# Row copies by ScalarE and VectorE in place of every 16th group's gathers in a graph network kernel

### What is the reference?

```python
def layer0(x, src, dst, edge_attr):                 # then x = layernorm(x + layer0(...))
    msg = relu(concat([x[src], edge_attr]) @ W_msg + b_msg)
    summed = segment_sum(msg, dst, N)
    counts = segment_sum(ones(E), dst, N)
    h = concat([x, summed / maximum(counts, 1)[:, None]]) @ W_upd + b_upd
    return relu(layer_norm(h) * gamma + beta + x)

def layer1(x, src, dst):                            # then out = layernorm(x + layer1(...))
    h = gelu(layer_norm(x) * ln1_g + ln1_b)
    hW = h @ W_conv                                 # self loops are added to src and dst
    agg = segment_sum(hW[src] * (dinv[src] * dinv[dst])[:, None], dst, N)
    f = layer_norm(x + agg + b_conv) * ln2_g + ln2_b
    f = gelu(gelu(f @ W1 + b1) @ W2 + b2)
    return x + f
```

### Which lines change?

Layer 0 leaves a second copy of the nodes' rows in SBUF (`table_t`, feature by partition, node by column; its first row is at first the counter `row`). In layer 1 group 15, 31, ..., 383 (24 of 391) has no gather by Pool. Its 512 rows are copied column by column of `table_t` into `cols_t`, 32 in each of the 16 steps before: 14 by ACT, 18 by DVE. Each engine loads the node numbers of its rows into registers from `xs` and then makes one copy of 128 partitions x 1 element per row. After every 128 rows PE turns the column block into a PSUM bank (`own["bank"]`, shared with the first of the four banks of the node chain's matmul), and after four blocks ACT copies the bank into the group's buffer. SyncE loads the indices of a block again after each use.

```diff
+COLS = 4
+SPAN = PACE // COLS
+STEP_ROWS = P // SPAN
+ACT_ROWS = 14
+OWN_GROUPS = GROUPS // PACE
 
 
...
@@ -115,7 +120,7 @@
 
     lags = [lag for lag, _ in edge_stages] + [0]
     head = 2 * PACE
-    whole = (GROUPS - 1 + min(lags) - head) // PACE
+    whole = (GROUPS - 1 - PACE - head) // PACE
 
     def place(hop):
         return READY + 1 + (hop if hop < 0 else hop * SPREAD // HOPS)
...
@@ -186,7 +191,8 @@
 
 
         sums = sb("sums", [P, SUMS])
-        row = sb("row", [1, SUMS])
+        table_t = sb("table_t", [P, SUMS])
+        row = table_t[0:1, :]
         rel = sb("rel", [P, GROUPS, J])
         srci = sb("srci", [P, GROUPS, J], I32)
         least = sb("least", [P, GROUPS])
...
+                xs = sb(L + "xs", [1, COLS, P], I32, ph)
+                cols_t = sb(L + "cols_t", [P, 2, P], F32, ph)
+                xs_in = [sem(f"xs_in{c}") for c in range(COLS)]
+                filled_act, filled_dve, col_t = sem("filled_act"), sem("filled_dve"), sem("col_t")
+                turn_fill_act, turn_fill_dve = sem("turn_fill_act"), sem("turn_fill_dve")
+
+            def is_own(k):
+
+                return own is not None and k % PACE == PACE - 1 and k < OWN_GROUPS * PACE
+
+            def columns(k):
+
+                return J - COLS if is_own(k) else J
+
+            def landed(i, k):
+
+                def rows_by(n):
+                    return 16 * sum(columns(m) for m in range(n % SLOTS, n + 1, SLOTS))
+
+                if not is_loop(i):
+                    return rows_by(k)
+                return i * (rows_by(k + se.unroll) - rows_by(k)) + rows_by(k)
+
+            def own_group(i, k):
+
+                return i + k // PACE
+
             def gather(i, k):
+                if columns(k) == 0:
+                    return
                 s = k % SLOTS
                 if not se.first(i, k, SLOTS):
                     after(pool, turn_pool, got_used, se.done(i, k - SLOTS))
                 after(pool, turn_pool, idx_ok, se.done(i, k))
-                for j in range(J):
+                for j in range(columns(k)):
                     pool.indirect_dma_start(
                         out=got[:, s, j, :], out_offset=None, in_=table,
                         in_offset=bass.IndirectOffsetOnAxis(ap=idx[:, s, j:j + 1], axis=0)
...
@@ -538,7 +574,7 @@
             def gathers_end():
 
                 for s in range(SLOTS):
-                    pool.wait_ge(got_in[s], 16 * J * len(range(s, GROUPS, SLOTS)))
+                    pool.wait_ge(got_in[s], landed(0, max(range(s, GROUPS, SLOTS))))
                 nums = [s.num for s in got_in]
                 pool.dma_reset(range(min(nums), max(nums) + 1))
 
...
@@ -551,9 +587,74 @@
                 s = k % SLOTS
                 if not se.first(i, k, SLOTS):
 
-                    after(act, turn_act, got_in[s], se.landed(i, k - SLOTS, SLOTS, 16 * J))
+                    after(act, turn_act, got_in[s], landed(i, k - SLOTS))
                 act.copy(idx[:, s, :], srci[:, bass.ds(se.item(i, k), 1), :].rearrange("p a j -> p (a j)")
                          ).then_inc(idx_ok, 1)
+
+            def load_column(m, c):
+
+                first = (m * PACE + PACE - 1) * GROUP
+                at = src[bass.ds(first, GROUP)].rearrange("(a p j) -> j a p", a=1, j=J)[J - COLS + c]
+                with nc.allow_non_contiguous_dma("the indices of one column"):
+                    sp.dma_start(xs[:, c, :], at).then_inc(xs_in[c], 16)
+
+            def first_columns():
+                for c in range(COLS):
+                    load_column(0, c)
+
+            def next_column(i, k):
+
+                c, off = divmod(k % PACE, SPAN)
+                if off != SPAN - 1 or not is_loop(i) and k // PACE >= OWN_GROUPS - 1:
+                    return
+                m = own_group(i, k)
+                sp.wait_ge(filled_act, m * COLS + (c + 1))
+                sp.wait_ge(filled_dve, m * COLS + (c + 1))
+                load_column(m + 1, c)
+
+            def fill(eng, i, k):
+
+                if not is_loop(i) and k >= OWN_GROUPS * PACE:
+                    return
+                c, off = divmod(k % PACE, SPAN)
+                m = own_group(i, k)
+                lo, hi = ((0, ACT_ROWS), (ACT_ROWS, STEP_ROWS))[eng is dve]
+                first, last = off * STEP_ROWS + lo, off * STEP_ROWS + hi
+                if off == 0:
+                    turn = turn_fill_act if eng is act else turn_fill_dve
+                    after(eng, turn, xs_in[c], (m + 1) * 16)
+                    if is_loop(i) or k // PACE * COLS + c >= 2:
+                        after(eng, turn, col_t, m * COLS + (c - 1))
+                nodes = nc.values_load_multi_w_load_instructions(
+                    xs[0:1, c, first:last], engines=[eng.engine], min_val=0, max_val=N - 1,
+                    skip_runtime_bounds_check_because="the indices are those of nodes")[1]
+                for r, node in zip(range(first, last), nodes):
+                    to, row_of = cols_t[:, c % 2, r:r + 1], table_t[:, bass.ds(node, 1)]
+                    copied = act.copy(to, row_of) if eng is act else dve.tensor_copy(to, row_of)
+                if off == SPAN - 1:
+                    copied.then_inc(filled_act if eng is act else filled_dve, 1)
+
+            def turn_column(i, k):
+
+                c, off = divmod(k % PACE, SPAN)
+                if off != SPAN - 1 or not is_loop(i) and k >= OWN_GROUPS * PACE:
+                    return
+                m = own_group(i, k)
+                pe.wait_ge(filled_act, m * COLS + (c + 1))
+                pe.wait_ge(filled_dve, m * COLS + (c + 1))
+                if c == 0 and (is_loop(i) or k >= PACE):
+                    pe.wait_ge(own["gelu"], m * J)
+                    pe.wait_ge(own["put"], m)
+                pe.transpose(own["bank"][:, c, :], cols_t[:, c % 2, :], ident[:]).then_inc(col_t, 1)
+
+            def put_columns(i, k):
+
+                if not is_own(k):
+                    return
+                s, m = k % SLOTS, own_group(i, k)
+                act.wait_ge(col_t, (m + 1) * COLS)
+                after(act, turn_act, got_used, se.done(i, k - SLOTS))
+                act.copy(got[:, s, J - COLS:J, :], own["bank"][:, 0:COLS, :]).then_inc(own["put"], 1)
 
             def copy_edges(i, k):
                 se.reuse(act, pre_ok, i, k, 2)
...
@@ -583,7 +684,10 @@
                 if layer == 0:
                     pe.wait_ge(relu_ok, se.done(i, k))
                 else:
-                    pe.wait_ge(got_in[k % SLOTS], se.landed(i, k, SLOTS, 16 * J))
+                    if columns(k) > 0:
+                        pe.wait_ge(got_in[k % SLOTS], landed(i, k))
+                    if is_own(k):
+                        pe.wait_ge(own["put"], own_group(i, k) + 1)
                 se.reuse(pe, flushed, i, k, 2)
                 if layer == 0:
                     se.reuse(pe, counted, i, k, 2)
...
@@ -629,7 +733,12 @@
             else:
                 stages = {"sp": [], "pool": [(0, gather)], "act": [(-AHEAD, lay_indices)],
                           "pe": [(0, segment)], "dve": [(-1, one_hot), (1, flush)]}
-            return stages, gathers_end, flushed, counted, seg_ok
+                if own is not None:
+                    stages["sp"] = [(-2, next_column)]
+                    stages["act"] = stages["act"] + [(-1, put_columns), (-3, lambda i, k: fill(act, i, k))]
+                    stages["pe"] = stages["pe"] + [(-2, turn_column)]
+                    stages["dve"] = stages["dve"] + [(-3, lambda i, k: fill(dve, i, k))]
+            return stages, gathers_end, flushed, counted, seg_ok, first_columns
 
 
 
...
@@ -904,6 +1013,8 @@
             def self_loop(i, k):
                 part = part_of(i, k)
                 after(act, turn_act, c["u_t"], st.done(i, k))
+                if keep:
+                    act.copy(nodes_of(table_t, st.item(i, k), part), ps_t[:, :, 0:part])
                 act.copy(nodes_of(sums, st.item(i, k), part), ps_t[:, :, 0:part]).then_inc(c["init"], 1)
 
             def ended():
...
@@ -933,11 +1044,12 @@
             f = sb(L + "f", [P, J, D], F32, ph)
             o = sb(L + "o", [P, J, D], F32, ph)
             ps_z = ps(L + "ps_z", [P, J, D], ph)
-            ps_f = [ps(L + f"ps_f{q}", [P, J, P], ph) for q in range(4)]
+            ps_f = [ps(L + f"ps_f{q}", [P, J, P], ph) if own is None or q else own["bank"] for q in range(4)]
             ps_t = ps_o = ps_z
             turn_dve = sem("node_turn_dve")
-            e = {n: sem("node_" + n) for n in ("w", "x_in", "aS", "conv", "xb", "z", "nrm", "n_t", "zT", "up", "gelu",
+            e = {n: sem("node_" + n) for n in ("w", "x_in", "aS", "conv", "xb", "z", "nrm", "n_t", "zT", "up",
                                                "down", "f", "s", "o", "out")}
+            e["gelu"] = sem("node_gelu") if own is None else own["gelu"]
             norm = [normalise(ph, sem, n) for n in range(2)]
 
             def weights():
...
@@ -1007,6 +1119,8 @@
```

(31 more changed lines are left out.)

### Where does the old version spend its time?

One profiled execution on the slowest core, in us unless ns is written; L12 is line 12 of the kernel. 1 busy time (PEld: TensorE's weight loads), 2 busy tenths in 40 slices (PEclk: granted clock), 3 DMA queues, 4 the chain that ended last, 5 costly groups with the idle time before them and its releaser, 6 DMA issues. The chain is left out here.

```text
span 4055.7 us, 58715 instructions
## 1 busy us (share of the span) xinstructions
PE 2407.5 (59%) x15151; PEld 2155.6 (53%) x15151; DVE 1436.9 (35%) x5196; ACT 908.9 (22%) x2191; POOL 2984.4 (74%) x3141
## 2 busy tenths in 40 slices
PE   6665666676677666766735545554555555455545
PEld 6665666566666656666634444444444444444444
DVE  4444445444544454444432222222222222222222
ACT  2333333333333333333310111111111111111111
POOL 4777777777777777777757777777777777777774
PEclk8787888787868888877855655565556556555656
DMA  5333443444344334433312222222222222222221
GB/s 194 108 110 115 120 115 107 115 125 112 106 115 130 111 102 122 126 107 115 112 47 57 58 63 58 58 63 58 57 58 63 58 58 58 63 58 58 58 63 42
DMA packets 184292, 356.80 MB, mean 88 GB/s; under 512 B 59246, under 2 KB 61305, under 8 KB 184136
## 3 DMA queue, kind: packets, MB, share of 16 engines
q0 software_dynamic: 100096, 205.20, 19.8%
q1 hardware_dynamic: 81498, 147.76, 11.3%
q10 hardware_dynamic: 2542, 2.39, 0.2%
HBM read 329.51 MB, written 25.60 MB: 88 GB/s over the span
## 5 line engine op out<-in xcount | busy, mean ns | idle before, releaser
L533 POOL DMA_INDIRECT both_got<-table,both_idx x3128 | 2959.8, 946 | 1018.0 <-issue 937.6
L592 PE MATMUL both_window<-both_hot,both_got 128*128 128x64 f32 x3128 | 691.0, 396 | 945.6 <-issue 579.8
L592 PEld LDWEIGHTS both_window<-both_hot,both_got 128*128 128x128 f32 x3128 | 637.9, 302 | 1017.1 <-issue 699.2
L618 DVE TENSOR_TENSOR sums<-both_window,sums 128x64 f32 x782 | 175.9, 225 | 1613.3 <-PE both_window L592 1439.7
L592 PE MATMUL both_window<-both_hot,both_msg 128*128 128x64 f32 x3128 | 448.8, 292 | 195.8 <-issue 124.7
L592 PEld LDWEIGHTS both_window<-both_hot,both_msg 128*128 128x128 f32 x3128 | 431.1, 213 | 219.5 <-issue 140.4
L611 DVE TENSOR_TENSOR both_msg<-both_ps_p,both_got 128x512 f32<-128x512 f32 x391 | 269.7, 690 | 761.1 <-DMA both_got<-table,both_idx 314.3
L571 PE MATMUL both_ps_e<-ident,both_ea 128*128 128x128 f32 x1564 | 291.8, 316 | 353.7 <-DMA both_ea<-in_edge_attr 328.3
L578 PE MATMUL both_ps_p<-wm,both_eaT 128*128 128x128 f32 x3128 | 486.4, 307 | 0.0
L578 PEld LDWEIGHTS both_ps_p<-wm,both_eaT 128*128 128x128 f32 x3128 | 453.9, 223 | 0.0
L565 ACT ACTIVATE both_msg<-both_msg 128x512 f32<-128x512 f32 x391 | 246.2, 630 | 880.4 <-DVE both_msg L611 872.5
(11 more groups left out here) (125 smaller groups left out, 1748.0 us busy)
## 6 DMA issues: line engine op xcount, KB each, us to landing
both_ea<-in_edge_attr SPq DMA_DIRECT2D x390, 256.0 KB
both_got<-table,both_idx POOLq DMA_INDIRECT x3128, 2.5
xb<-in_x SPq DMA_DIRECT2D x24, 256.0 KB, 6.2
table<-tb SPq DMA_DIRECT2D x24, 256.0 KB, 3.9
both_xb<-in_x SPq DMA_DIRECT2D x24, 256.0 KB
x_dram<-both_x SPq DMA_DIRECT2D x24, 256.0 KB
table<-both_u SPq DMA_DIRECT2D x24, 256.0 KB
both_x<-x_dram SPq DMA_DIRECT2D x24, 256.0 KB
```

What stands on the lines that cost most here:

```text
L533: pool.indirect_dma_start(out=got[:, s, j, :], out_offset=None, in_=table, in_offset=bass.IndirectOffsetOnAxis(ap=idx[:, s, j:j + 1], axis ...
L592: last = pe.matmul(win_sum[k % 2], rows, hot[:, k % 4, j, :], start=(j == 0), stop=(j == J - 1))
L618: dve.tensor_tensor(to, win_sum[k % 2], to, ALU.add).then_inc(flushed, 1)
```

### How long did it take before?

| | before |
|---|---|
| time, median of 3 | 4053.44 us (4052.28 to 4055.34) |
| the profiled execution's own time | 4057.62 us |
| its span | 4055.7 us |
| PE busy | 2407.5 us (59%) |
| DVE busy | 1436.9 us (35%) |
| ACT busy | 908.9 us (22%) |
| Pool busy | 2984.4 us (74%), x3128 gathers of 946 ns |
| first gather of layer 1 | at 2061.49 us |

### What was predicted before the run?

Pool was taken to bound layer 1: 4053 us, less 120 for 24 groups taken from it, plus 15 for bursts of node work and 1 for the table copy, gave about 3950 us, range 3925 to 4190.

### Faster or slower?

New time over old: 1.2863, so slower.

| | before | after |
|---|---|---|
| time, median | 4054.39 us (4 runs, 4052.28 to 4055.59) | 5215.01 us (4 runs, 5212.58 to 5217.66) |
| ratio, 95% interval | | 1.2863 [1.2841, 1.2886] |
| span of the profiled execution | 4055.7 us | 5214.0 us |
| first gather of layer 1 | at 2061.49 us | at 2062.77 us |
| DVE busy | 1436.9 us (35%) | 2253.6 us (43%) |

The kernel became 1161 us slower, and all of it lies in layer 1: the first gather of that layer starts 1.3 us later than before, the rest of the span went from 1994 to 3151 us.

The account below looks back on a forecast made before the run.

Parts of the forecast that it names:

- Pool bounds layer 1: Layer 1: Pool, at 5.01 us per group, waits for nobody; taking 24 of 391 groups from it saves 120 us.
- The price of a register list: Register loads in each step: 0.5 us once, then 40 to 70 ns per row, leaving DVE at 3.9 us per group.
- The 0.5 us once: Fixed part of each list load, from DVE's 0.46 us idle after the one-hot, ahead of a flush.
- Row copies: Copies in each step, 14 on ACT and 18 on DVE: 97 ns each on ACT, about 75 ns on DVE.
- VectorE's old work: DVE's existing work in layer 1: 1.13 us per group, from 90 us busy in 400 us.
- a way to end slower: Register loads one after another at some 200 ns: DVE needs 6.2 us per group, about 4510 us; slower had chance 0.38.
- The bursts of node work: Node work where PE, DVE and ACT wait for each other: eats 15 us of the gain.
- the extra copy of the table: Additional table copy ahead of layer 1: adds 1 us.
- the rival: Register loads on DVE at some 200 ns each, making DVE the bound: about 4510 us; slower had chance 0.38.

### Why was the prediction wrong?

The main cause of the slowdown is the register load of VectorE (DVE in the profile; ScalarE is ACT). In every step of layer 1 it loads 18 node numbers from SBUF into registers by one instruction of 4.05 us, about 220 ns per register, and its queue stands still meanwhile. VectorE's step grew to 8.16 us per group, where Pool needs 4.70, so VectorE took Pool's place as the bound. With that list alone cut to one register (0.30 us), and all 18 copies at 18 addresses, ScalarE's list and every new wait kept, the kernel took 3938.17 us, 0.9719 [0.9703, 0.9736] of the time before. With ScalarE's list cut in its place it took 5217.16 us.

The prediction was 3950 us, in a range of 3925 to 4190. Point by point:

- Pool bounds layer 1, and 24 groups less of it are worth 120 us: right as a mechanism. Once VectorE's load was short the kernel gained 113 us, and Pool waited for nobody between 3000 and 3400 us. In the kernel after none of it could show.
- The price of a register list, put at 0.5 us once and 40 to 70 ns per row after, so that VectorE's step would be 3.9 us and stay under Pool's 4.70: this is the step that failed, for VectorE. No row stood behind that slope. Its list loads took 300 ns for 1 register, 2066 for 9, 3171 for 14 and 4050 for 18: between each two of these 220 ns per register, on a base of some 80 ns. The prediction's 0.5 + 18 x 0.055 is about 1.5 us of load, 2.6 us too little in every step. For ScalarE the guess held: 279 ns for 1 register, 1228 for 14, 1467 for 18, some 60 to 73 ns per register.
- The 0.5 us once came from the 0.46 us that VectorE stands idle before a flush, read as a fixed cost. Most of it was a load of one register, which the kernel before shows under the line of `value_load` (ns, min/median/max):

```profile
L614 DVEq TENSOR_LOAD <-base_i x80: 299/305/317, 2500.6 to 2896.0; - x80
```

One register at 305 ns gives no slope, and the prediction took the small one.
- Row copies of about 75 ns on DVE and 97 on ACT: ACT's came out at 100 ns (14 in 1.40 us), DVE's at 117 (18 in 2.10 us). The rows of the copies' line (ns, min/median/max) say why:

```profile
L633 DVEq FUSED_REGOPS  x882: 46/46/53, 3002.1 to 3394.4; - x177
L633 DVE COPY both_cols_t<-table_t x882: 152/154/156, 3002.2 to 3394.5; 128x1 f32 x177
L633 ACTq FUSED_REGOPS  x686: 37/37/37, 3008.4 to 3400.0; - x172
L633 ACT COPY both_cols_t<-table_t x685: 185/187/193, 3008.5 to 3400.0; 128x1 f32 x172
```

An address instruction of 46 ns stands before each of VectorE's copies and lengthens the row of copies: with one address for all, 18 of them took 1.19 us, 66 ns each. ScalarE's 37 ns did not show in its copies: 14 took 1.40 us with 14 addresses and with one. The prediction named the 46 ns and then priced a row at 0.13 us with the load in it, which left 75 ns for the copy and nothing for its address: 1.35 us against 2.10, a miss of 0.75 us per step.
- VectorE's old work of 1.13 us per group: a further, smaller miss. That is its busy time. The flush has a register load of its own, whose 0.47 us of idle time were hidden while VectorE waited for PE's product of the gathered rows and count once it is the bound; with the idle time ahead of the one-hot it is 0.67 us per group.
- The prediction also named a way to end slower, with register loads one after another at some 200 ns each, 6.2 us per group and 4510 us, and gave slower a chance of 0.38. This is the mechanism that happened, at 220 ns. It was sized too small: it had 80 ns per copy and no address (1.44 us, measured 2.10), no idle time ahead of flush and one-hot (0.67 us), and 3.6 us for the loads where they took 4.05. Together that is about 1.8 us more, 8.0 and not 6.2 us per group. The range ended at 4190 us, far below even the prediction's own price for this way.
- The bursts of node work, 15 us, and the extra copy of the table, 1 us: with VectorE's list short the kernel took 3938 us, where 4052 - 120 + 1 is 3933. Some 5 us are left over for the bursts and all else, not 15; Pool waited for nobody in the 400 us that were looked at. Layer 1 began 1.3 us later in the changed kernel.

The Trainium skill, in Runtime: NRT & Kernel Launch, section Instruction fetch mechanics, puts a register load at about 200 ns per register "even for bulk". By its section The launch sequence those registers are loaded from HBM; here they are loaded from SBUF. By that price 18 registers take an estimated 3.6 us. VectorE's 220 ns per register agree with it; ScalarE's 60 to 73 ns do not, and there the measurement decides.

The copies are a cost only on top of the load. With the lists in full and two copies on each engine per step, four in place of 32, the kernel took 4480.87 us, 734 us less than with all copies and still 429 us over the kernel before; with all copies and VectorE's list at one register it was faster than before. Taken alone, the copies fit into VectorE's spare time, and the list load does not.

### What carries over to other kernels?

Busy shares do not count register loads: here an engine at 40% was the bound. Before work is moved to an engine by addresses held in registers, read the durations of its queue's own instructions (here 300 ns for a single load) and multiply by the number of registers, one by one, unless a row shows that a list is cheaper. And give the range room for the rival's full price: VectorE pays in each of 384 steps here, so once it is the bound 2.6 us misjudged in a step are 1000 us.

### What was not expected of the hardware?

- The same kind of list load took VectorE far longer than ScalarE. VectorE: 1 register 300 ns, 9 in 2066, 14 in 3171, 18 in 4050. ScalarE: 1 in 279, 14 in 1228, 18 in 1467. With a single register they are equal within 10%, so a single load tells nothing of a list. What makes VectorE's list slow is not shown by these runs; its lists also began at another place of the index tile than ScalarE's, and that was not varied by itself.
- Splitting the list does not help: 9 + 9 registers took 4.13 us and the kernel 5251.14 us.
- A copy of 128 partitions x 1 element lasts 154 ns on VectorE, but 18 of them in a row took 1.19 us from one address, 66 ns each, and 2.10 us, 117 ns each, with an address instruction of 46 ns before each. On ScalarE 14 took 1.40 us, 100 ns each, with an address instruction of 37 ns before each or with one for all.
- PE's granted clock in layer 1, a mean over its two levels (1.2 and 2.4 GHz), fell from 0.59 to 0.53 of full speed, so nearly all of the time at the lower one, while PE's busy time in 400 us fell from 209 to 153 us; the matmuls of `down` went from 288 to 441 ns. It did not set the time: in that stretch VectorE, the bound, waited for PE nowhere.
